# A four-layer graph network: the order of layer 2's last rows during layer 3's projection

## The diff under test

In layer 3's projection, ScalarE bends a row of the tail behind the normalised row of an even tile and ahead of the copy of h, one tile later than before (even tiles 2 to 12, before odd tiles 1 to 11); the square root for the last moments and the exp table load stand ahead of the copy of h too. VectorE does the divide of even tiles and the lift of odd ones ahead of the low part (`cut_xT`), and what follows them behind it, and closes the moments at tile 15, not 16. In the prologue (layer 2's alone: layer 3 has none of its own) GpSimd clears the pads of `parts` only when the moments are ready, and ScalarE loads the exp table at the end, not behind the square root.

```diff
--- before.py
+++ after.py
@@ -1428,6 +1428,8 @@
             nc.gpsimd.memset(shifts[:, 0:1], B_SHIFT).then_inc(consts_ready, 1)
             nc.gpsimd.memset(shifts[:, 1:2], B_SHIFT - U_SHIFT).then_inc(consts_ready, 1)
             nc.gpsimd.memset(ones[:], 1.0).then_inc(consts_ready, 1)
+
+            pool.wait_ge(moments_ready, 1)
             nc.gpsimd.memset(parts[:, 1, :, :, COLS:PART_ROW], 0.0).then_inc(pads_ready, 1)
 
         def projection():
@@ -1534,29 +1536,29 @@
 
         def prologue():
             find_deviations(0)
-            act.wait_ge(consts_ready, 3)
-            load_exp()
             normalise_first(0)
             normalise_first(1)
             for c in range(C):
                 round_W(c)
                 if c % 2:
                     copy_xT(c // 2)
+            act.wait_ge(consts_ready, 3)
+            load_exp()
 
         def projection(tail):
             for t in range(T):
                 if t + 2 < T:
                     normalise_first(t + 2)
+                if tail and t % 2 == 0 and 0 < t // 2 <= T - HELD:
+                    tail.bend(HELD + t // 2 - 1)
+                if tail and t == 15:
+                    find_deviations(1)
+                if tail and t == 16:
+                    load_exp()
                 copy_h(t)
                 if t + 2 < T:
                     copy_xT(t + 2)
                 store_h(t)
-                if tail and t % 2 and t // 2 < T - HELD:
-                    tail.bend(HELD + t // 2)
-                if tail and t == 15:
-                    find_deviations(1)
-                if tail and t == 16:
-                    load_exp()
                 for q in range(2):
                     t0, cnt = BATCHES[q]
                     if t == t0 + cnt + 3:
@@ -1955,20 +1957,24 @@
                     dve.wait_ge(f_done, 2 * T)
                     dve.wait_ge(tops, 1)
                     v.tensor_tensor(f2_top[:], f2_top[:], f2[:, :, T - 1], ALU.max).then_inc(tops, 1)
+
+                if tail and t % 2 == 0 and t // 2 < T - HELD:
+                    tail.finish_step(HELD + t // 2, 0)
+                if tail and t % 2 and 3 <= t < 3 + 2 * (T - HELD):
+                    tail.finish_step(HELD + t // 2 - 1, 8)
                 if t + 2 < T:
                     cut_xT(t + 2)
                 for q in range(2):
                     if t == sum(BATCHES[q]) + 2:
                         turn_out(q)
                 if tail and t % 2 == 0 and t // 2 < T - HELD:
-                    for s in range(3):
+                    for s in (1, 2):
                         tail.finish_step(HELD + t // 2, s)
                 if tail and t % 2 and 3 <= t < 3 + 2 * (T - HELD):
-                    for s in (8, 9):
-                        tail.finish_step(HELD + t // 2 - 1, s)
+                    tail.finish_step(HELD + t // 2 - 1, 9)
                 if tail and t == 14:
                     find_variances(1)
-                if tail and t == 16:
+                if tail and t == 15:
                     finish_moments(1)
                 for pair in range(signs_until(t - 1) // 2, signs_until(t) // 2):
                     select_below(0, pair)
```

## The program it belongs to

```python
def layer_2(x, adj, W, a1, a2):                     # 8 heads of 64
    Wh = jnp.einsum('nd,hdo->hno', x, W)
    f1 = jnp.einsum('hno,ho->hn', Wh, a1)
    f2 = jnp.einsum('hno,ho->hn', Wh, a2)
    e = jax.nn.leaky_relu(f1[:, :, None] + f2[:, None, :], negative_slope=0.2)
    attention = jax.nn.softmax(jnp.where(adj[None] > 0, e, NEG_INF), axis=-1)
    out = jax.nn.elu(jnp.einsum('hnm,hmo->hno', attention, Wh))
    return jnp.transpose(out, (1, 0, 2)).reshape(x.shape[0], 512)
# layer 3 is the same without the elu
x = _layernorm(x + layer_2(x, ...), axis=-1)
x = _layernorm(x + layer_3(x, ...), axis=-1)
```

## Where the time went without the edit

| what | value |
|---|---|
| time, median of 3 runs | 3335.84 us (3335.58 to 3336.25) |
| profiled execution, its own time | 3335.39 us |
| its span in the profile | 3333.3 us |
| TensorE matmul busy | 3178.8 us, 95% |
| VectorE busy | 2387.6 us, 72% |
| ScalarE busy | 2030.2 us, 61% |
| GpSimd busy | 296.3 us, 9% |
| granted TensorE clock, mean | 0.982 of full |
| layer 2's prologue | 1252.8 to 1263.4 us |
| layer 3's projection | 2288 to 2390 us |

### One profiled run, no edit

The page is one execution under the profiler, slowest core; times in us unless marked ns, Lnnn a source line. Parts: engine busy times, 40 slices in busy tenths (PEclk is TensorE's granted clock), DMA queues, the critical chain, the costliest instruction groups (busy, mean ns, idle before and its releaser), DMA issues.

```text
span 3333.3 us, 77958 instructions
## 1 busy us (share of the span) xinstructions
PE 3178.8 (95%) x30547; PEld 2998.8 (90%) x30547; DVE 2387.6 (72%) x5056; ACT 2030.2 (61%) x2731; POOL 296.3 (9%) x387
## 2 busy tenths in 40 slices
PE   7999999868999988899999999999899999999997
PEld 4777777658999988899999999999799999999997
DVE  3444444666777773798887788876698888698985
ACT  3222222333333335688878899895688778788885
POOL 1722222220000002100000000001200000000000
PEclk9999999889999998999999999999999999999999
DMA  6444444543111217523223344454532222444541
GB/s 209 147 128 127 127 127 126 176 155 97 50 55 49 57 38 240 170 75 100 72 61 145 147 166 175 168 182 152 186 110 74 76 83 64 191 155 163 198 157 56
DMA packets 182986, 419.36 MB, mean 126 GB/s; under 512 B 75919, under 2 KB 78025, under 8 KB 176579
## 3 DMA queue, kind: packets, MB, share of 16 engines
q1 hardware_dynamic: 149309, 354.93, 32.1%
q10 hardware_dynamic: 32454, 57.54, 4.7%
q0 software_dynamic: 960, 3.15, 0.3%
HBM read 288.40 MB, written 127.17 MB: 125 GB/s over the span
## 4 chain that ended last, share of the span: by engine, by line
PE 53%; DVE 5%; ACT 2%; issue 1%; DMA 1%; ACTq 0%; SPq 0%; DVEq 0%
PE e_acc L2140 25%; PE e_acc L2142 25%; PE e_acc L2083 2%; ACT e_sign L1503 1%; DVE e_rest L1731 1%; DMA e_x_in<-x_scratch 1%; DVE e_above L1678 0%; DVE e_rest L1727 0%; DVE e_parts L1735 0%; ACT e_xT_high L1485 0%; PE e_acc L2067 0%; DVE e_parts L1729 0%; DMA e_f_row<-r_scratch 0%; DVE e_xT_low L1637 0%; DVE e_parts L1733 0%
## 5 line engine op out<-in xcount | busy, mean ns | idle before, releaser
L2140 PE MATMUL e_acc<-e_parts,e_above 128*128 128x195 bf16 x10816 | 1828.0, 248 | 16.3 <-DVE e_parts L1735 11.2
L2142 PE MATMUL e_acc<-e_parts,e_below 128*128 128x195 bf16 x10816 | 1827.8, 248 | 0.0
L1503 ACT ACTIVATE e_sign<-e_f_row,e_f 128x896 int8<-128x896 f32 (+1 forms) x1664 | 1498.6, 976 | 306.1 <-DVE e_below L1671 296.6
L2140 PEld LDWEIGHTS e_acc<-e_parts,e_above 128*128 128x128 fp8e4 x10816 | 1060.3, 98 | 20.0 <-issue 11.7
L2142 PEld LDWEIGHTS e_acc<-e_parts,e_below 128*128 128x128 fp8e4 x10816 | 1060.1, 98 | 0.5
L1671 DVE TENSOR_TENSOR e_below<-e_sign,mask 128x448 int32<-128x448 int32 (+1 forms) x832 | 488.5, 588 | 85.7 <-PE e_acc L2142 71.9
L1678 DVE TENSOR_TENSOR e_above<-e_below,mask 128x448 int32<-128x448 int32 (+1 forms) x832 | 484.4, 585 | 0.9
L1689 DVE TENSOR_REDUCE e_halves<-e_acc 128x130 f32<-128x390 f32 x416 | 222.0, 559 | 200.5 <-PE e_acc L2142 200.4
L473 ACT ACTIVATE ag_maskT<-ag_pT 128x384 fp32r<-128x384 bf16 (+1 forms) x234 | 112.4, 480 | 403.7 <-PE ag_pT L514 369.5
L958 ACT ACTIVATE L1a_w_high<-L1a_weights 128x256 fp32r<-128x256 f32 x338 | 141.1, 418 | 301.4 <-PE L1a_acc L1016 293.6
L555 PE MATMUL ag_pA<-x_high,ag_maskT 128*128 128x512 f32 x676 | 287.0, 425 | 1.8 <-ACT ag_maskT L473 1.8
(11 more groups left out here) (238 smaller groups left out, 3743.7 us busy)
## 6 DMA issues: line engine op xcount, KB each, us to landing
e_parts<-parts_scratch SPq DMA_DIRECT2D x32, 2912.0 KB, 10.6
parts_scratch<-e_parts SPq DMA_DIRECT2D x16, 2912.0 KB, 11.5
ag_adj<-in_adj SPq DMA_DIRECT2D x50, 576.0 KB, 3.8
e_y_in<-y_scratch SPq DMA_DIRECT2D x52, 256.0 KB, 3.7
x_scratch<-e_x_out ACTq DMA_DIRECT2D x52, 256.0 KB, 3.8
h_scratch<-e_h_out ACTq DMA_DIRECT2D x52, 256.0 KB, 3.2
ag_adj<-in_adj SPq DMA_DIRECT2D x25, 511.5 KB, 5.6
e_f_row<-r_scratch SPq DMA_DIRECT2D x28, 448.0 KB, 4.3
```

The lines of the kernel that those rows point to most:

```text
L1503: nc.scalar.activation(sign[:, at % S_RING, j % 2, 0:cnt * P // 4].bitcast(I8), f1_row[:, n % 2, 0:cnt * P], ACT.Sign, bias=f2[:, h, j:j + ...
L2140: nc.tensor.matmul(acc[:, tile % 8, 0:COLS], high[:, at % W_RING, j % 2, i * P:(i + 1) * P], parts[:, h % 2, j, 0, 0:COLS], start=j == 0, ...
L2142: last = nc.tensor.matmul(acc[:, tile % 8, 256:256 + COLS], low[:, at % W_RING, j % 2, i * P:(i + 1) * P], parts[:, h % 2, j, 1, 0:COLS], ...
```

## Measured

The edit hardly moved the run time (-0.15%).

| | before | after |
|---|---|---|
| time, median | 3335.64 us (22 runs) | 3329.86 us (22 runs) |
| ratio | | 0.9985, 95% interval 0.9979 to 0.9991 |
| profiled execution, its own time | 3335.39 us | 3332.72 us |
| its span | 3333.3 us | 3330.6 us |
| layer 3's projection, copy of h of tile 0 to that of tile 25 | 101.84 us | 96.99 us |

The kernel is faster by 5.8 us, under 0.2%. The two profiled executions differ by 2.7 us only, so the stages have to be read one by one: the changed projection is 4.85 us shorter and the changed prologue 0.48 us. What lies outside them has the same code, and moves by itself: layer 1 ends 3.2 us later in the trace of after (layer 2's prologue starts at 1256.03 us there, before at 1252.82), layer 2 from tile 1 on is 1.2 us longer, and what follows layer 3's projection takes 941.4 us against 943.3.

What follows compares the result with a forecast made beforehand. TensorE should pace layer 3's projection, but VectorE and ScalarE's hand-overs held it up; TensorE bounds attention. 6.6 - 0.3 + 0.7 + 1.4 + 0.8 = 9.2 us off 3335.8 gives 3326.6 us, 8 in 10 between 3323.2 and 3331.0.

Steps and rivals of the forecast that it cites:

- The cause: Layer 3's projection: divide or lift fills VectorE's 1.16 us idle before each low part, taking 1.4 us off two tiles' 8.2.
- a pair: Layer 3's projection: two successive row tiles fall from 8.19 us to 7.0, allowing for ScalarE's bend of about 1.2 us.
- The opposite way: Layer 3's projection: bends delay every second tile by 1.2 us, six times 7.2 us, row loads come late; about 3338 us.
- Tiles 0 to 12: Layer 3's projection: six two-tile steps, the first gaining somewhat less, save 6.6 us, near TensorE's 6.2 us of idle time.
- The first f row: Layer 3's projection, around tiles 12 and 13: waiting for this row eats perhaps 0.3 us of the gain.
- The last lift: Layer 3's projection, around tiles 12 and 13: this work on VectorE gives 0.7 us back.
- The table loads: Layer 3's projection: square root and its 1.28 us load move into 2.36 us idle before tile 15's copy, gaining 1.4 us.
- so it stays: Whole kernel: all 9.2 us gained lie ahead of attention, which TensorE bounds, and are therefore kept.
- Layer 2's prologue: Before layer 2's tiles: later pad memset and exp load shorten the start; weight DMAs then set it, so only 0.8 us.

## Looking back

### Why the prediction was right about the cause and too high in the sum

**The cause.** The prediction said that in layer 3's projection VectorE and ScalarE hand each tile to and fro, and that the divide and the lift would fill VectorE's idle 1.16 us ahead of the low part. That is the main cause of the measured 5.8 us. In the kernel before, with VectorE's new order as the only edit, the stage from tile 0 to tile 25 took 97.66 us, 4.18 us less than before, and the whole kernel 4.0 us less; the whole change gives 96.99 us, 4.85 less. In the changed kernel, with VectorE's order alone put back, the stage took 100.86 us, and the whole kernel took 3333.78 us, a ratio of 0.9997 with an interval that takes in 1. Two row tiles together, a pair, went from 8.19 us to 7.06, and the forecast was 7.0.

**The opposite way.** The prediction's strongest case against itself was that the bends, now ahead of the copy of h, hold up every second tile by their full 1.2 us, and that the kernel ends at 3338 us. In the pairs they hold it up by 0.1 us at most: in the trace of after the intervals of tiles 3 to 9 alternate between 3.48 and 3.59 us, and with the bends where they were, and VectorE's new order, the pair took 7.04 us. Only the last bend costs something: tiles 11 to 12 took 4.06 to 4.10 us in the five traces with VectorE's new order and the bends' new place, 3.58 with the bends where they were. Nor do that case's own terms, as they read, give its time: 7.2 us on 3335.8, with the gains cancelled by late row loads, would be 3343.0 us.

**The sum.** 9.2 us were forecast and 5.8 measured. That lies inside the range, but under the 0.2% to which 0.82 of the chances went; the outcome within 0.2% had been given 0.15. Four terms were off. By the starts of the copy of h, before against after:

- Tiles 0 to 12, forecast 6.6 us, measured 48.60 - 44.05 = 4.55. Here the size of the step failed. The forecast of 6.6 us comes to five pairs at 1.2 us and the first at 0.6. The first gave 0.42, for tiles 1 to 2 had nothing to give (3.58 us before, 3.60 after); three gave 1.13 or 1.14; the pair of tiles 8 to 10 gave 0.07 and the last 0.65. The forecast took the DMAs as they came before. A row tile is normalised only when its load has landed; the load stands in SyncE's queue behind the tail's store and load, which wait for VectorE, and at tile 10 of this trace it took 5.8 us to land and made ScalarE wait for 1.15 us. With the load issued ahead of them tiles 9 to 10 took 3.61 us, not 4.73, and tiles 0 to 12 took 43.05. But with the old order of the queue, in the run with layer 2's prologue put back, the wait was absent too (3.58 and 42.90 us), so this loss comes and goes between executions. The last pair's loss is the 0.5 us of the last bend.
- The first f row, forecast a loss of 0.3 us, measured 0.68 in this trace, where ScalarE waited 1.35 us for it and not 0.65. In the five other traces with VectorE's new order it waited 1.57 to 2.25 us: the load takes 5.4 us to land in the trace of after and is issued one tile ahead. The last lift gave 0.83 us, forecast 0.7.
- The table loads, forecast a lasting 1.4 us, gave 10.44 - 8.78 = 1.66 us in tiles 15 to 17. The step that failed is "so it stays": tiles 17 to 19 took 10.38 us, not 8.80, and gave 1.58 us back. In the changed kernel with the square root and the table loads put back behind the store of h, tiles 15 to 17 took 10.45 us and tiles 17 to 19 took 9.18, so their new place is worth 0.47 us over tiles 15 to 19; the medians, 1.9 us apart with overlapping intervals, do not settle how much lasts. In tiles 17 to 19 ScalarE issues the store of the second batch of f rows, which took 2.07 us; the normalised row behind it came late, TensorE idled for 1.84 us and then ran transposes and about twelve matmuls at half clock. The kernel before has a like slow stretch one tile earlier, where TensorE idled for 2.13 us and then ran at half clock, ahead of an issue of 1.59 us; both were in its trace, and the forecast took no account of them. With that store, and the load behind it, issued by SyncE tiles 17 to 19 took 6.80 us at full clock and the kernel 3326.48 us, 9.8 under the kernel before. The Trainium skill, in "DMA: Bandwidth & Descriptors", section "Rules for kernel authors", says that spreading DMAs over the issuing engines brings no bandwidth and saves only the sequencer's issue time. The trace agrees as to the issue time, 2.07 us on ScalarE's queue and 0.34 on SyncE's; no run here measures the bandwidth apart.
- Layer 2's prologue, forecast 0.8 us, measured 0.48 in the one pair of traces and 0.12 as a mean over eight. The copy of the extra columns did fall from 2.03 us to 0.27 once GpSimd's memset of the pads no longer ran beside it, and was 2.03 us again with the prologue put back. The Trainium skill, in "GPSIMD Engine Reference", section "Specifications", says that GpSimd shares its SBUF interfaces with VectorE, in contention with VectorE instructions in a mode with two ports or with two SBUF inputs. The trace agrees that the two contend; whether this copy, which has one input, runs in such a mode, no run here shows. But what was gained was waited for at once, on the second row tile and on W, as these rows of ScalarE after show:

```profile
1261.82 0.81 ACT L1477 ACTIVATE e_x_out<-e_y_in,e_shift,e_first_rstd 128x512 f32<-128x512 f32 x1 [2.13 <-DMA e_y_in<-y_scratch]
...
1263.13 1.18 ACT L1535 ACTIVATE e_W_high<-e_W 128x528 fp32r<-128x528 f32 x2 [0.51 <-DMA e_W<-in_L_gnn_W]
```

The prediction named the weight DMAs as what then sets the start, and still counted 0.8 us.

The stage terms add up to 4.55 - 0.68 + 0.83 + 1.66 - 1.58 + 0.07 (tiles 19 to 25) = 4.85 us, and with the prologue's 0.48 to 5.3, against 5.8 by the medians.

**What stays open.** Why the issue of the second row store took 1.6 to 2.3 us in six of the seven traces in which ScalarE issued it, and 0.49 us in the one with the row load first, was not tried. Size is not the reason by itself: the store of the first batch, as large and from the same queue, took 0.43 to 0.48 us in all eight traces. Nor was a run made that has both the row load first and the store moved. Half clock showed within the stage in seven of the eight traces, at tiles 12 to 15, 15 to 17 or 17 to 19; the one without it is that with the row load first, whose stage was the shortest, 94.01 us, though its median is only 0.3 us under that of the change. So one trace of each kernel leaves a term such as 1.6 us for the table loads open to chance, and the intervals of the whole times, 3 to 4 us to either side in the experiments, are wider than any term but the main one and that of the moved store.

### What to carry to other kernels

Where two engines hand a tile to and fro, look at the idle time ahead of each hand-over: work that nobody waits for at once belongs there, and where the other engine does its own side work may matter little. A stage that is sped up runs into the DMAs whose latency it used to hide, so read issue to landing and the number of tiles they are issued ahead before the gain of a pair is multiplied. A gain at one tile can be lost at a later one: here a long DMA issue on a computing engine took it back, and cost twice where TensorE's clock fell behind it. Stretches at half clock move between tiles from one execution to the next, so more than one trace of a kernel is needed before a term of 1 or 2 us is trusted.

### What the runs showed of the hardware

- A DMA issue on ScalarE's queue, mostly 0.34 us, took 2.07 us for a store of 28 KB in 56 rows, and ScalarE's next instruction waited for it. The same store took 0.34 us from SyncE's queue, and a store of the same size 30 us earlier took 0.43 us from ScalarE's.
- TensorE fell to half clock (1.2 GHz, from 2.4) after idle times of 1.84 and 2.88 us, which came behind other idle stretches, and four matmuls of 264 columns took 1.08 us, not 0.65. After 2.97 us of idle time in another run it did not. The Trainium skill, in "TensorE: Matmul & The Clock Gate", section "What's actually happening", says that the clock is halved by default and that activity releases it; the rows agree in that the clock fell across idle time and came back in the matmuls behind it, but the 2.97 us show that it does not fall each time.
- A copy of 128x64 on VectorE took 2.03 us beside memsets of 1.35 and some 0.5 us on GpSimd, in all three traces with them, and 0.27 us without them, in all five others.
- The same code behind layer 3's projection took either 941.4 to 941.7 or 943.1 to 943.3 us in eight traces, a step of 1.7 us. No edit touched this part, and kernels with the change and without it stand on both sides. Its cause is not known.
